# ScalarE sums X two groups ahead in the convolution stage, and TensorE takes the sums ahead of its first round

### What is the reference?

```python
def _gn(v, G=16, eps=1e-5):
    ...
    m = jnp.mean(g, axis=(2, 3, 4), keepdims=True)
    s = jnp.var(g, axis=(2, 3, 4), keepdims=True)
    return ((g - m) / jnp.sqrt(s + eps)).reshape(v.shape)
...
x = x + _L0_conv_ref(_gn(x), L0_conv_kernel, 1, 2)      # one 5x5 kernel on every channel; x is (4, 32, 512, 512) f32
x = x + _L1_conv_ref(_gn(x), ...)                       # second stage, not touched
```

### Which lines change?

ScalarE makes both sums of groups 0 and 1 before its first group. In group n it then works on X of group n + 2: the total after the squares of Y of round 0, the squares after those of round 1. TensorE takes the sums of group n + 1 before round 0 of group n, and not between rounds 0 and 1.

```diff
--- before.py
+++ after.py
@@ -217,43 +217,49 @@
         def _(act):
             A = nc.scalar.activation
 
-            def sum_x(k, n):
-
-                act.wait_ge(x_loaded[k % NX], 16 * LOADS * ((n - k % NX) // NX + 1))
-                if isinstance(n, int) and n < 2:
-                    if n == 1:
-                        act.wait_ge(x_sums, 1)
+            def total_x(k, n):
+                A(junk[:, 0:NS, :], X[k % NX][:, :, :], ACT.Copy, accum_out=part1[k % 2][:, 0:1]).then_inc(x_summed, 1)
+
+            def square_x(k, n):
+                A(junk[:, 0:NS, :], X[k % NX][:, :, :], ACT.Square, accum_out=part1[k % 2][:, 1:2]).then_inc(x_sums, 1)
+
+            def square_y(k, n, r):
+                act.wait_ge(y_ready, UNITS * n + 4 * r + 4)
+                parts = 32 * lanes(r)
+                A(view(junk, 0, [[1, 4 * W]], parts), view(Y[k % NY], 4 * r * W, [[1, 4 * W]], parts), ACT.Square,
+                  accum_out=ysq[k % 2][0:parts, r:r + 1]).then_inc(y_squared, 1)
+
+            act.wait_ge(band_ready, 2)
+            for n in range(2):
+                act.wait_ge(x_loaded[n], 16 * LOADS)
+                if n:
+                    act.wait_ge(x_sums, n)
+                total_x(n, n)
+                act.wait_ge(x_summed, n + 1)
+                square_x(n, n)
+
+            def group(k, n, more):
+                if isinstance(n, int) and n == 0:
+                    act.wait_ge(x_sums, 2)
                 else:
-
-                    act.wait_ge(y_squared, ROUNDS * (n - 1))
-                A(junk[:, 0:NS, :], X[k % NX][:, :, :], ACT.Copy, accum_out=part1[k % 2][:, 0:1]).then_inc(x_summed, 1)
-                act.wait_ge(x_summed, n + 1)
-                A(junk[:, 0:NS, :], X[k % NX][:, :, :], ACT.Square, accum_out=part1[k % 2][:, 1:2]).then_inc(x_sums, 1)
-
-            def square_y(k, n, more):
-
+                    act.wait_ge(y_squared, ROUNDS * n)
                 if not (isinstance(n, int) and n < 2):
                     act.wait_ge(y_summed, n - 1)
+                square_y(k, n, 0)
                 if more:
-                    act.wait_ge(x_sums, n + 2)
-                for r in range(ROUNDS):
-                    act.wait_ge(y_ready, UNITS * n + 4 * r + 4)
-                    if r or not more:
-                        act.wait_ge(y_squared, ROUNDS * n + r)
-                    parts = 32 * lanes(r)
-                    A(view(junk, 0, [[1, 4 * W]], parts), view(Y[k % NY], 4 * r * W, [[1, 4 * W]], parts), ACT.Square,
-                      accum_out=ysq[k % 2][0:parts, r:r + 1]).then_inc(y_squared, 1)
-
-            act.wait_ge(band_ready, 2)
-            sum_x(0, 0)
-
-            def group(k, n, more):
+                    act.wait_ge(x_loaded[(k + 2) % NX], 16 * LOADS * ((n + 2 - (k + 2) % NX) // NX + 1))
+                    act.wait_ge(sums1_ready, n + 1)
+                    act.wait_ge(y_squared, ROUNDS * n + 1)
+                    total_x(k + 2, n + 2)
+                    act.wait_ge(x_summed, n + 3)
+                else:
+                    act.wait_ge(y_squared, ROUNDS * n + 1)
+                square_y(k, n, 1)
+                act.wait_ge(y_squared, ROUNDS * n + 2)
                 if more:
-                    if not (isinstance(n, int) and n == 0):
-
-                        act.wait_ge(sums1_ready, n)
-                    sum_x(k + 1, n + 1)
-                square_y(k, n, more)
+                    square_x(k + 2, n + 2)
+                    act.wait_ge(x_sums, n + 3)
+                square_y(k, n, 2)
 
             for n in range(NX):
                 group(n, n, True)
@@ -262,7 +268,7 @@
                     group(k, NX * m + k, True)
             for k in range(NX):
                 n = NG - NX + k
-                group(k, n, n + 1 < NG)
+                group(k, n, n + 2 < NG)
 
         @block.vector
         def _(dve):
@@ -444,6 +450,9 @@
 
             def group(k, n, more):
                 gate(gband_ready, n + 1)
+                if more:
+                    pe.wait_ge(x_sums, n + 2)
+                    sums1(k + 1)
                 for r in range(ROUNDS):
 
                     free = UNITS * n + 4 * r + 4 - 6
@@ -452,12 +461,6 @@
                     else:
                         gate(y_ready, free)
                     conv(gband[k % 2], gbandl[k % 2], X[k % NX], r, range(4), FIRST + 4 * r)
-                    if r == 0 and more:
-                        pe.wait_ge(x_sums, n + 2)
-
-                        pe.wait_ge(gband_ready, n + 1)
-                        sums1(k + 1)
-
                 nc.tensor.matmul(p2[0:1, 0:1], mask[0:1, 0, 0:1], mask[0:1, 0, 0:1], start=True, stop=True).then_inc(conv_done, 1)
 
             for n in range(NX):
```

### What did one profiled run look like?

One profiled execution on the slowest core, in us unless ns is written; L12 is line 12 of the kernel. 1 busy time (PEld: TensorE's weight loads), 2 busy tenths in 40 slices (PEclk: granted clock), 3 DMA queues, 4 the chain that ended last, 5 costly groups with the idle time before them and its releaser, 6 DMA issues.

```text
span 12947.6 us, 485603 instructions
## 1 busy us (share of the span) xinstructions
PE 10943.2 (85%) x210378; PEld 4906.4 (38%) x210378; DVE 10814.8 (84%) x8174; ACT 9991.6 (77%) x6534; POOL 701.7 (5%) x1160
## 2 busy tenths in 40 slices
PE   5666658889888888888888888888988888888888
PEld 2333323334433344434334443443434444433333
DVE  3434438999999999999999999999999999999998
ACT  4555547888888888888888888888888888888887
POOL 3333330000000000000000000000000000000000
PEclk9888878999999999999999999999999999999999
DMA  6555545555555555555555555555555565555554
GB/s 157 163 161 163 160 114 117 118 128 132 127 118 119 131 132 125 119 119 132 131 122 117 125 132 126 117 121 132 131 125 116 124 132 126 117 121 132 130 126 101
DMA packets 796538, 1663.00 MB, mean 128 GB/s; under 512 B 178225, under 2 KB 178578, under 8 KB 745458
## 3 DMA queue, kind: packets, MB, share of 16 engines
q1 hardware_dynamic: 737394, 1499.36, 52.3%
q0 software_dynamic: 57344, 134.33, 2.9%
HBM read 961.66 MB, written 671.10 MB: 126 GB/s over the span
## 4 chain that ended last, share of the span: by engine, by line
PE 56%; DVE 12%; issue 9%; SPq 4%; DMA 2%; ACT 2%; DVEq 0%; ACTq 0%
PE acc L1187 29%; PE acc L1266 11%; PE ln L1187 6%; PE ln L1222 4%; PE ln L1212 3%; DVE prod L1102 2%; DVE ud L1061 2%; DVE fo L1038 2%; PE ln L1225 2%; DMA yd<-ysc 2%; DVE yd L1086 2%; DVE uz L1061 2%; DVE yd L1078 2%; PE acc L1276 1%; ACT anchor L820 1%
## 5 line engine op out<-in xcount | busy, mean ns | idle before, releaser
L1102 DVE SCALAR_TENSOR_TENSOR prod<-ratio,prod 128x2048 f32<-128x2048 f32 x2048 | 4684.1, 2287 | 224.8 <-PE acc L1187 75.0
L1102 DVE SCALAR_TENSOR_TENSOR prod<-ratio,anchor 128x2048 f32<-128x2048 f32 x1024 | 2341.5, 2287 | 156.0 <-ACT anchor L820 93.4
L1187 PE MATMUL acc<-prod,cst 32*32 32x512 f32 x49152 | 2386.5, 645 | 34.9 <-issue 27.5
L820 ACT ACTIVATE anchor<-anchor 128x2048 f32<-128x2048 f32 x1024 | 1942.6, 1897 | 0.1
L428 PE MATMUL pc<-X,gband 32*32 32x512 f32 x24320 | 1146.6, 686 | 299.4 <-DVE Y L353 210.1
L1187 PEld LDWEIGHTS acc<-prod,cst 32*32 32x32 f32 x49152 | 897.5, 107 | 845.9 <-issue 666.9
L353 DVE SCALAR_TENSOR_TENSOR Y<-smap,nrm,pc 128x512 f32<-128x512 f32 (+1 forms) x768 | 529.2, 742 | 799.8 <-PE pc L428 799.8
L1187 PE MATMUL acc<-anchor,cst 32*32 32x512 f32 x16384 | 817.6, 675 | 448.0 <-DVE yd L1086 218.6
L1187 PE MATMUL acc<-prod,wa 32*32 32x512 f32 x24576 | 1008.5, 599 | 0.0
L1212 PE MATMUL ln<-sq,s 128*32 128x256 f32 (+1 forms) x9216 | 708.9, 419 | 353.9 <-ACT sq L837 149.8
L244 ACT ACTIVATE junk<-Y 128x2048 f32<-128x2048 f32 (+1 forms) x192 | 366.9, 1911 | 821.9 <-DVE Y L353 814.3
(11 more groups left out here) (177 smaller groups left out, 17677.9 us busy)
## 6 DMA issues: line engine op xcount, KB each, us to landing
xt<-y SPq DMA_DIRECT2D x512, 256.0 KB, 4.4
ysc<-y SPq DMA_DIRECT2D x1024, 128.0 KB, 2.9
yd<-ysc SPq DMA_DIRECT2D x256, 512.0 KB, 5.7
ya<-ysc SPq DMA_DIRECT2D x512, 256.0 KB, 5.7
asc<-ya SPq DMA_DIRECT2D x512, 256.0 KB, 3.9
dsc<-yd SPq DMA_DIRECT2D x256, 512.0 KB, 4.5
yd<-dsc SPq DMA_DIRECT2D x1024, 128.0 KB, 4.4
z<-asc SPq DMA_DIRECT2D x1024, 128.0 KB, 7.1
```

The source lines that it names most:

```text
L820: A(anchor[i][:, :], anchor[i][:, :], ACT.Exp, scale=-1.0).then_inc(anchor_ready, 1)
L1102: STT(out=prod[slot][:, :], in0=ratio[name][:, :], scalar=RATIO_MAX, in1=src[:, :], op0=ALU.min, op1=ALU.mult).then_inc(prod_ready, 1)
L1187: ins = MM(dst[32 * j:32 * j + 32, q, :], weights[32 * q:32 * q + 32, :], src[32 * q:32 * q + 32, 512 * j:512 * j + 512], start=start, sto ...
```

### How fast was the old version?

| what | value |
|---|---|
| median of 3 runs | 13002.36 us (12994.05 to 13022.15) |
| the profiled execution's own time | 12949.24 us |
| its span | 12947.6 us |
| mean granted TensorE clock | 0.949 |

### What happened to the run time?

Change in run time: -0.41%.

The changed kernel takes 12956.2 us (median of 7 runs, 12944.9 to 12971.44), the kernel before 13002.36 us (7 runs, 12975.31 to 13039.24). The ratio is 0.9959 with a 95% interval of 0.9948 to 0.997: faster by 46 us, or 0.41%.

A forecast was written before the change was run, and what follows sets the result against it. A loop through three engines, with TensorE waiting for ScalarE, bounds the first stage. 22.3 us plus 1.6 for stalls and 2 for clock gives 25.9 a group, 2.4 saved, about 150 in all: 12,850 us, range 12,755 to 12,940.

The forecast's parts named there:

- the direction: Whole kernel: faster by over 0.2%, given a chance of 0.88.
- the moved wait: First stage: TensorE's wait for ScalarE, 4.7 us a group, moves from before round 1 to before round 0.
- the bare cycle: First stage, one group before the two remaining costs are added: 7.4, 7.0 and 7.9 us, together 22.3 us.
- the low clock behind the wait: First stage: over 4 us idle between round 2 and round 0 drops TensorE's clock in most groups, about 2 us.
- the term for the stalls of the instruction supply: First stage: TensorE's instruction supply stalls, 83.5 us in 53 groups, stay at 1.6 us each, partly hidden before.
- The strongest way to a slower end: First stage: stalls near 7 us fall fully on path, clock low all round 0; group 29 us, kernel 13,045 us.

### Why the prediction missed

The prediction was 12,850 us in a range of 12,755 to 12,940; 12,956 was measured. The runs bear out the direction, the moved wait, and two of the three terms (the bare cycle and the low clock behind the wait); the term for the stalls of the instruction supply was far too small.

**The main cause of the measured outcome.** The change shortened TensorE's wait for ScalarE, but most of the time so won was lost again to stalls of TensorE's instruction supply, which arise while the loads of X fill the DMA engines. With the loads left out, the changed kernel takes 12757.09 us and the kernel before 13007.76: the change is worth 251 us. With them it is worth 46 us. A group of the first stage needs 23.4 us without the loads and 27.3 with them after the change, and 27.9 and 28.2 before it. So the loads cost 3.9 us a group after the change and 0.3 before, since before it TensorE waited up to 7.1 us in 40 of 53 groups for ScalarE's sums between rounds 0 and 1. ScalarE made them beside round 0, so a stall in round 0 only shortened that wait; after the change the wait stands ahead of round 0, and nothing behind the stall absorbs it. In the kernel before, taking away 82 us of stalls lengthened the waits for ScalarE by 105 us (in a stretch of 1,500 us). That the stalls are those of instruction supply rests on two things: they are gone without the loads, with the same instructions of TensorE, and with the loads they come after the same matmuls of the loop (62, 142 and 118 of round 0), three matmuls later when the sums are taken out from ahead of round 0. The page Runtime: NRT & Kernel Launch of the Trainium skill, section Instruction fetch mechanics, states that an engine's instructions are refilled in blocks of 16 KiB and that the fetch is hidden by the pace of issue. The trace agrees with the blocks (199 instruction packets with 3.26 MB in 1,500 us, 16 KB each, before the change) and not with the second part: the engine stood still for 2.4 to 2.9 us in three of four consecutive groups of the changed kernel, around such a packet.

**Step by step.**

- The bare cycle of 22.3 us (7.4 from round 1's evictions through the squares of Y, of X and the sums; 7.0 to round 1; 7.9 to the end of its evictions) was close. Without the loads a group took 21.7 us where the clock stayed up (7.1, 6.7 and 7.8 us) and 23.4 on average. That the wait is moved ahead of round 0 and not removed was right too: it is 187.0 us over 55 groups, 3.4 us each where over 4 was forecast, and putting the sums back between rounds 0 and 1, with ScalarE's new order kept, takes it away and brings the kernel to 12846.2 us, 173 us under the kernel before (13019.04 beside it).
- The low clock behind this wait, taken as about 2 us a group, was about right: 23.4 less the 21.7 of a group without it is 1.7 us. (The prediction says that a round at the low clock took 7.9 us and one at full clock 5.55; 7.9 is a full-clock round with its evictions. Behind the 7.10 us wait round 1's matmuls ran 7.26 us, 1.75 more than the 5.51 at full clock.) Filling the wait with other matmuls cut the time at 1.2 GHz from 7.7 to 3.6 us a group, and the group by 1.2 us.
- The step that failed: "stalls of TensorE's instruction supply, 83.5 us in 53 groups, 1.6 us each", as all that these stalls would cost. The 83.5 us are idle time alone, and the low clock that follows a stall was put at nothing. In the changed kernel the idle time by "issue" is 108.3 us over 55 groups, 2.0 us each, and TensorE is at 1.2 GHz for 7.7 us a group where it is 3.9 without the loads. The clock drops 88 times in 56 groups with the loads and 48 times without. Half of the 3.8 us more at half clock, 1.9 us, is an estimate of what this costs. The two add up to 3.9 us, and by 3.9 us a group with the loads (27.3) is measured longer than one without (23.4). So the idle time was under-sized by 0.4 us, and the larger part of the miss is the second drop of the clock. With the measured terms the sum is 21.7 + 1.7 + 2.0 + 1.9 = 27.3 us a group, 0.8 under the 28.2 of the kernel before and not 2.4 as forecast. The prediction called the stalls partly hidden in the kernel before; measured, they cost it 0.3 us a group there.
- The strongest way to a slower end (29 us a group, 13,045 us) named both, the supply stalls falling fully on the path and a low clock in round 0 as well, but priced the stalls at near 7 us in a group; measured were 3.9 us, low clock included.

### What carries over to other kernels?

A wait that stands on the critical path hides other waits behind it; their cost after it is gone isn't what the profile charges to them now. Before a wait is shortened, ask which of the stalls in the same stretch it absorbs, above all where all DMA engines are busy and an engine with a long stream of short instructions must fetch more of them. Price a stall with what the clock loses behind it, and not by its idle time alone: here the two were about equal. And look at where the consumer of a prepared value sits: here the sums were ready in time for the old place, between rounds 0 and 1 (12846.2 us), and not for the new one (12956.2 us).

### What did the runs show of the hardware?

- In stretches in which X loads keep the 16 DMA engines busy, TensorE stands still at fixed places of its instruction stream: around one packet of 16 KB, whose own transfer takes 1.4 us, the engine's matmul starts stand over 3 us apart. The share of instruction packets of the DMA engines' time is only 1.0%, so the share tells nothing of the cost. Transfers of 1.4 us occur without the loads too, so a delay ahead of the packet is likelier than a slower one, but that was not tested by itself, nor was it seen which engine a packet is for; what is shown is that without the loads the stalls end, with the same instructions and the same stores of Y.
- At the turn of the loop over four groups the kernel before took 14.9 us from round 2's first eviction to that of round 0, and 6.7 us elsewhere; without the loads it took 9.0 us there.
- The stores of Y landed in 6.0 us (median, 112 KB each) with the loads and in 2.6 us without them.
- In one group of the changed kernel the granted clock was 0.50 (1.2 GHz) shortly after an idle time of 3.38 us, and 0.50 again after a stall of 2.92 us inside a round. Such an idle time did not bring the clock down every time: in the kernel without loads it was 1.00 through the whole group that began with 3.40 us of idle time, and 8 of 56 groups there kept the short 21.7 us. With no wait for ScalarE at all (sums behind round 0) TensorE was still at 1.2 GHz for 6.5 us a group.
- Six more matmul instructions and six more weight loads in each group of the first stage went with a second stage that took 170 us longer (11313 us against 11143), though its source is the same. The five other traces have 11095 to 11189 us there. What moves it wasn't tried.
